# Thirteen extra TensorE products a quad, read by nobody, in front of the waits of a recurrence

## The diff under test

A new function multiplies two constant bf16 tiles (`ones_b` as weights, 128 columns of `scale_row`) into columns 256 to 383 of the other quad's r bank, which nothing reads. It is called in every quad but the first: twice before the wait for the state's high part and once before that for its low part in step 0, once before the wait for the low part in steps 1 to 3, once before the wait for z's tanh in steps 1 to 3, and once before the wait for the low part of r*h in every step. That makes 4 + 3 x 3 = 13 calls.

```diff
-        count_at, wsum_at = 2 * E, 3 * E
+        count_at, wsum_at, spare_at = 2 * E, 3 * E, 2 * P
...
+            def keep_busy(o):
+                add(r_ps[o][:, spare_at:spare_at + P], ones_b[:, :], scale_row[:, :])
+
             def gru_quad(k, p, last=False):
...
                     if s == 0:
+                        if side:
+                            keep_busy(o)
+                            keep_busy(o)
                         pe.wait_ge(hp_ready, 3 * q + 1)
                         add_high(r_at, w_new, 1, h_prev_p)
                         add_high(z_at, w_new, 0, h_prev_p)
+                        if side:
+                            keep_busy(o)
                         pe.wait_ge(hp_ready, 3 * q + 3)
...
                         pe.wait_ge(e_ready, n - 2)
                         add_high(r_at, w_new, 1, g_e_p)
                         add_high(z_at, w_new, 0, g_e_p)
+                        if side:
+                            keep_busy(o)
                         pe.wait_ge(e_ready, n)
...
+                    if s > 0 and side:
+                        keep_busy(o)
                     pe.wait_ge(z_tanhed, 4 * q + s + 1)
                     pe.wait_ge(rh_ready, n + 1)
                     add(c_at, w_prod[:, 0, :], g_rh_p[:, 0, :])
                     add(c_at, w_prod[:, 1, :], g_rh_p[:, 0, :])
+                    if side:
+                        keep_busy(o)
                     pe.wait_ge(rh_ready, n + 3)
                     add(c_at, w_prod[:, 0, :], g_rh_p[:, 1, :]).then_inc(c_done, 1)
```

## The computation

```python
def step(h, inp):
    x_t, prop = inp
    comb = jnp.concatenate([x_t, h], axis=-1)
    z = jax.nn.sigmoid(comb @ Wz + bz)
    r = jax.nn.sigmoid(comb @ Wr + br)
    comb2 = jnp.concatenate([x_t, r * h], axis=-1)
    h_cand = jnp.tanh(comb2 @ Wh + bh)
    h_new = (1.0 - z) * h + z * h_cand
    h_next = jnp.where(prop, jnp.tanh(h_new @ Wp + bp), h_new)
    return (h_next, h_new)
...
# first layer, after the recurrence: shared expert, router, two of twelve experts a token
ys = _geglu(xf @ Ws1 + bs1) @ Ws2 + bs2
logits = (xf @ Wr + br) / TAU
top_val, top_idx = jax.lax.top_k(logits, 2)
```

## Where the time went without the edit

| what | value |
|---|---|
| time, median of 3 | 831.32 us (830.96 to 832.08) |
| profiled execution | 831.7 us, span 829.1 us |
| PE busy | 646.1 us, 78% of the span |
| VectorE busy | 586.0 us, 71% |
| ScalarE busy | 341.2 us, 41% |
| chain that ended last | PE 44%, DVE 33%, issue 10% |
| mean granted TensorE clock | 0.716 of full speed |

### One profiled run, no edit

How to read it: one execution, slowest core, us unless ns; L and a number is a source line. 1 busy time by engine, 2 the same in 40 slices (tenths; PEclk the granted TensorE clock), 3 DMA queues, 4 the chain that set the end, 5 groups by cost and what they waited for, 6 DMA issues and landing times.

```text
span 829.1 us, 20173 instructions
## 1 busy us (share of the span) xinstructions
PE 646.1 (78%) x5071; PEld 510.9 (62%) x5072; DVE 586.0 (71%) x2705; ACT 341.2 (41%) x1123; POOL 274.9 (33%) x534
## 2 busy tenths in 40 slices
PE   2299999999999999949999999994775757575432
PEld 1277777777777777737777777773554646454311
DVE  4277777777887778875444444441489999999995
ACT  1133333333333333314444444442255666666563
POOL 4024444444444444450000000001776646563230
PEclk9996666666676656658999999998555555555655
DMA  7500000000000000021111111111110010100000
GB/s 254 213 22 28 27 27 27 27 27 27 27 27 27 27 27 27 24 64 43 51 51 51 51 51 51 51 51 36 38 33 22 26 32 25 35 25 13 8 12 26
DMA packets 40506, 35.40 MB, mean 43 GB/s; under 512 B 6979, under 2 KB 37024, under 8 KB 40096
## 3 DMA queue, kind: packets, MB, share of 16 engines
q1 hardware_dynamic: 35520, 26.32, 10.3%
q0 software_dynamic: 4096, 8.40, 3.4%
q10 hardware_dynamic: 864, 0.39, 0.2%
HBM read 22.96 MB, written 12.06 MB: 42 GB/s over the span
## 4 chain that ended last, share of the span: by engine, by line
PE 44%; DVE 33%; issue 10%; DMA 4%; ACT 3%; POOL 3%; SPq 2%; DVEq 1%; ACTq 0%; POOLq 0%
PE bank L616 10%; PE bank L828 9%; PE bank L838 6%; PE bank L813 3%; PE bank L831 3%; PE bank L626 3%; PE bank L604 2%; DVE g_rh L1189 2%; DVE amax L1536 2%; DVE g_rh_p L1191 2%; DVE xt_sb L1528 2%; POOL we_sb L555 2%; DVE stats L1476 2%; PE bank L633 2%; ACT g_r L967 2%
## 5 line engine op out<-in xcount | busy, mean ns | idle before, releaser
L555 POOL DMA_INDIRECT we_sb<-slots_out,slot x64 | 65.4, 1022 | 226.2 <-DMA slots_out<-e_y 204.5
L828 PE MATMUL bank<-we_sb,xg_t 128*128 x450 | 99.6, 332 | 0.0
L626 PE MATMUL bank<-ws_sb,h 128*128 128x128 f32 x256 | 90.8, 456 | 0.0
L909 PE MATMUL bank<-r_t,rwh_sb 128*128 128x32 f32 x254 | 74.2, 385 | 15.0 <-ACT r_t L1101 13.8
L909 PEld LDWEIGHTS bank<-r_t,rwh_sb 128*128 128x128 f32 x254 | 64.1, 311 | 28.6 <-ACT r_t L1101 26.6
L1029 ACT ACTIVATE e_at<-bank 128x384 f32<-128x384 f32 x75 | 36.8, 490 | 103.9 <-PE bank L813 103.9
L616 PE MATMUL bank<-g_rh_p,w_prod 128*128 128x32 f16 x384 | 50.8, 198 | 35.6 <-DVE g_rh L1189 19.6
L616 PEld LDWEIGHTS bank<-g_rh_p,w_prod 128*128 128x128 f16 x384 | 35.3, 112 | 66.8 <-ACT g_z L969 22.2
L537 POOL DMA_INDIRECT slots_in<-h_tok,sent x64 | 65.8, 1028 | 25.9 <-issue 25.4
L971 ACT ACTIVATE g_c<-bank 128x32 f32<-128x32 f32 x128 | 25.2, 197 | 106.0 <-PE bank L616 106.0
L1364 DVE TENSOR_TENSOR xg_t<-bank,xg_t 128x128 f16<-128x128 f32 x75 | 21.8, 291 | 63.6 <-ACT xg_t L1021 63.6
(11 more groups left out here) (220 smaller groups left out, 1850.5 us busy)
## 6 DMA issues: line engine op xcount, KB each, us to landing
xg<-slots_in SPq DMA_DIRECT2D x75, 64.0 KB, 1.7
slots_out<-e_y SPq DMA_DIRECT2D x75, 64.0 KB, 1.6
e_gl<-in_we SPq DMA_DIRECT2D x32, 144.0 KB, 2.1
we_sb<-in_we SPq DMA_DIRECT2D x1, 2304.0 KB, 16.6
res<-in_x_tok SPq DMA_DIRECT2D x1, 2048.0 KB, 11.5
out<-o_sb SPq DMA_DIRECT2D x32, 64.0 KB, 1.5
xt_sb<-in_x_t SPq DMA_DIRECT2D x1, 1792.0 KB, 7.1
slots_in<-h_tok,sent POOLq DMA_INDIRECT x64, 2.3
```

What stands on the lines that cost most here:

```text
L555: pool.indirect_dma_start(out=y_got[:, k, 2 * m + p, :], out_offset=None, in_=slots_out, in_offset=bass.IndirectOffsetOnAxis(ap=slot[:, k, ...
L626: return pe.matmul(a_ps[:, at], h2[p][:, :, :], ws1_sb[:, at], start=(part == 0), stop=False, skip_group_check=True)
L828: pe.matmul(ps[p][:, 0:HR], xg_t[p][:, x_part, :], we1_p[:, ds(e * (2 * HR) + (at + w_part * W_LO), HR)], start=(x_part == 0 and w_part == ...
L909: pe.matmul(rx_ps[p][:, s * BATCH:(s + 1) * BATCH], rwh_sb[:, :], prev, start=False, stop=False, skip_group_check=True).then_inc(r_done, 1)
```

## On the chip

New time over old: 0.9976, so close to no change.

| what | before | after |
|---|---|---|
| time, median (18 runs each) | 832.34 us (830.62 to 833.59) | 830.07 us (828.32 to 832.19) |
| ratio | | 0.9976 (95% interval 0.9968 to 0.9985) |
| profiled execution, span | 831.7 us, 829.1 us | 828.55 us, 826.7 us |
| mean quad of the recurrence | 10.26 us | 10.17 us |
| VectorE busy | 586.0 us | 586.4 us |

The kernel is 2.3 us faster (0.24%). The mean quad runs from one propagation's tanh to the next, between about 59 and 345 us, 28 quads in each trace; 28 x (10.258 - 10.174) = 2.3 us, which is nearly all of the 2.4 us between the spans of the two traces (the changed kernel loses 0.5 us ahead of these quads and gains 0.6 behind them).

What follows compares the result with a forecast made beforehand. It took one chain handed round PE, ScalarE and VectorE, four steps and a propagation a quad, to bound the kernel. A 10 us gain less some 2 us given back made about 823 us, 8 in 10 between 816 and 838.

Steps and rivals of the forecast that it cites:

- Held at the high level, thirteen products fit PE's gaps, and a quad gains 0.42 us: Recurrence quads at the high clock: the thirteen added products fit PE's gaps, saving 0.42 us a quad, 13 us over 31.
- Step 0 falls to 2.15 us and the other steps give 0.09 us between them: A quad's steps at the high clock: first step from 2.48 to about 2.15 us (0.33 saved), the others about 0.09 together.
- Three quarters of the quads, 23 of 31, gain 10 us: Recurrence: the high clock holds for most of it, so 23 quads gain 0.42 us each, 10 us.
- A quad that is low throughout takes 0.8 us more, and the falls come to 2 us in all: Low-clock quads: about eight added products stand in PE's chain, 0.8 us or so a quad; low stretches give back some 2 us.
- The way to the other side, 838 us: Recurrence: clock keeps falling, half the quads' time low; 16 x 0.8 us added against 15 x 0.42 gained; slower given 0.35.

## Looking back

### Why the prediction named the right way but a gain more than three times too large

The prediction said 823 us, 8.3 us below the 831.3 it started from; measured were 830.07 us against 832.34, a gain of 2.3 us. The measured time lay within its range of 816 to 838.

**The main cause.** The change gains because TensorE is at its high level in more quads through step 0, where PE's own products bound the chain: that step takes 2.07 us at the high level and took about 2.5 before. It gains little because in 16 of the 28 quads in the trace the clock still falls within 1.4 us after the state's propagation, so that the low stretch lies on just this step, which with the extra products then takes up to 2.73 us, 2.66 on average. Twelve quads saved 0.44 us each (5.2 us), and the other sixteen took 10.44 us on average in place of 10.26 (2.9 us given back); the difference is the 2.3 us. With seven more such products between step 2 and the propagation the falls vanish, every quad takes 9.82 us and the kernel 818.7 us.

**Held at the high level, thirteen products fit PE's gaps, and a quad gains 0.42 us: right.** A held quad takes 9.82 us against 10.26, a gain of 0.44; with twenty it is 9.82 as well.

**Step 0 falls to 2.15 us and the other steps give 0.09 us between them: right in sum, not in its parts.** Step 0 came to 2.07 us from 2.48 on average, which is 0.41 us of the 0.44. Steps 1 and 2 at the high level took 2.28 and 2.22 us, as before the change.

**Three quarters of the quads, 23 of 31, gain 10 us: this is the step that failed.** It was 12 of 28, and they gained 5.2 us. The prediction had the clock held by the amount of extra work in a whole quad. What counted, as far as these runs go, was how busy PE is ahead of each fall. All 16 falls between 58 and 345 us came 0.0 to 1.4 us after a propagation. In the 4 us ahead of a propagation PE was busy for 3.52 us in a quad at the high level. Seven more products from step 2 to the propagation made that 3.73 and removed the falls; seven more in steps 0 and 1 left it at 3.52, and left 14 falls and a ratio of 1.0000.

**A quad that is low throughout takes 0.8 us more, and the falls come to 2 us in all: too small, and wrong in its parts.** No quad was low throughout; each low stretch lasted some 3.4 us. But all of them lay on step 0, so they were many and small: 0.18 us each over 16 quads, 2.9 us.

**The way to the other side, 838 us, did not come about.** Its mechanism exists: with the four products of step 0 alone the clock is not held, that step takes 2.59 us in most quads and the kernel 835.7 us, ratio 1.005.

**That the clock carries the gain, and not the order or the number of the instructions, is shown.** With the thirteen products cut from 128 to 12 columns, at the same places, the clock between 200 and 250 us is 0.66 (0.90 with all columns, 0.69 before) and the ratio 1.0005.

The Trainium skill, "TensorE: Matmul & The Clock Gate", section "A second HAM failure mode: psum-queue depth-cycling", tells of a kernel whose PE stands idle for very short times between groups of matmuls and whose clock swings between the two levels for that. This trace agrees: no gap of PE in the 28 quads is longer than 0.3 us, and the granted clock went from 1.00 to 0.50 and back sixteen times.

What stays open: which of the seven late products are needed; why, of quads that hold the same instructions, 12 kept the clock and 16 lost it (with only the nine products of steps 1 to 3 the 4 us ahead of a propagation are as busy, yet 22 of 28 lost it, so what PE does there is not all that counts); and how the timed gain of 2.2 us with only the nine products of steps 1 to 3 comes about, since the one trace of that variant has a mean quad of 10.25 us and shows 0.1 us of it. Part of the last is that its traced execution was a slower one and the traced one of the kernel before a faster one: their spans differ by 0.5 us, the median spans by 1.8. None was tried further.

### What to carry to other kernels

A mean of the granted clock is not a time: with seven more products in steps 0 and 1 the clock between 250 and 300 us was 0.93, higher than the 0.90 of the changed kernel, and yet the gain was gone (ratio 1.0000 in place of 0.9976). Find the stretch in which PE's own products bound the chain, and ask whether the clock is high there. To keep it there, try products nobody reads in the stretch ahead of the falls where PE waits most, as worked here, and be sparing with them in the step that PE bounds as long as the clock still falls there: at the high level twenty of them in a quad took no longer than thirteen, in a low step each cost up to about 0.1 us.

### What the runs showed of the hardware

A product of 128 bf16 columns took 0.11 us of the chain at the low level in the trace of the kernel before. The Trainium skill, "TensorE: Matmul & The Clock Gate", section "Back-to-back issue gap", gives N / 1.2 ns at the low level, which for 128 columns is 107 ns; the trace agrees with its 0.11 us.

What I had not expected is how much a few products decide, if they stand in the right place. Twenty extra products a quad held the granted clock at 1.00 from 54 us to the end of the recurrence, and twenty with seven of them in another place let it fall fourteen times between 58 and 345 us. The low stretches of the changed kernel, of the kernel with only the nine products of steps 1 to 3 and of that with seven more in steps 0 and 1 mostly lasted about 3.4 us; before the change most lasted 6.8. And 12 columns in place of 128 had no effect on the mean clock, though their number, their weight loads and their waits were the same: 0.66 to 0.70 in each 50 us between 100 and 300 (0.64 to 0.69 before the change).
